# An attention layer on eight cores: split fp32r matmuls replaced by plain fp32 ones on half of the array

## The chip, the cores and the metric

One Trainium2 chip, all 8 cores, one launch. Every core runs the same program on its own 256 of the 2048 query rows. No core talks to another. The metric is the device time of the slowest core, in microseconds (us); the time before is the median of 3 runs.

## What is computed

x is (1, 2048, 128); 16 heads of 64; everything is float32.

```python
qkv = (x @ qkv_w.T).reshape(1, 2048, 3, 16, 64)
q, k = rope(q), rope(k)                      # halves of 32: t1*c - t2*s, t1*s + t2*c
scores = einsum('bhqd,bhkd->bhqk', q, k) / 8
kb = -max(bias_p, .01) * log1p(max(bias_a, .01) * |k - q|)
attn = softmax(scores + kb)
x = layernorm(x + (attn @ v) @ out_w.T)
x = layernorm(x + x @ sign(weight).T)
```

## The kernel before, in words

**Work and order.** A core has 256 queries (two tiles of 128, `qt`) against 2048 keys (16 blocks of 128) for 16 heads. The program is written out by hand, engine by engine, with semaphores; nothing is scheduled for it. Heads are taken in pairs for projection and rotation (a pair fills 128 partitions with its 2 x 64 features) and one at a time for the attention itself.

**The loop.** `for k in range(SLOTS)`: 64 slots, four to a head; a slot covers four key blocks for both query tiles. In a slot TensorE does: eight transposes of the exponentials (`transpose`, L460), four score matmuls for a unit five slots ahead (`score(k + LOOK)`, L446), eight matmuls of the transposed exponentials of the slot before with x (`times_x(k - 1)`, L471 and L473), and in some slots an output projection (`project_out`, L485), a key projection of a later pair (`project`, L424 to L426), or a product M of a pair (L417). 24 key chunks, 6 query projections and 6 M products are placed so; 8 key chunks and more come ahead of the loop.

**Split fp32r.** An fp32r matmul keeps part of a float32 value, so each operand is kept as a high and a low part. Keys: `k_hl[h]` holds the high part of head h's 64 features in partitions 0 to 63 and the low part in 64 to 127; `q_hl[h]` holds high queries doubled and low queries doubled, so two full-height matmuls per 512 keys (`part` 0 and 1) sum all the products. The parts are made after the rotation (ScalarE rounds, L820; GpSimd subtracts, L377) and carried into `k_hl` and `q_hl` by SyncE's transfers (`stack`, L266 and L269: six for each head).

**No V.** The kernel multiplies the exponentials with x itself, split into `x_hi` and `x_lo`, and then with M = wv.wo of the head (64-row matmuls L417, `m_sb`). The transposed exponentials `pT` need a high part (ScalarE, `split_high`, L837) and then a low part (VectorE, `split_low`, L665, which waits for the high one): two passes over each 128x512 tile.

**Rotation of a pair (from pair 2 on).** ScalarE empties the projections into `raw` (L778, L782); four transfers (`rotate`, L260) bring the swapped 32-row groups into `rot`; GpSimd does two multiplications and an addition (L369, L371, L372), and the subtraction of L377. `raw` and `rot` are rings of two pairs, so a projection into them waits until the `stack` transfers of the pair two before have landed (L770 to L776).

**The bias.** `toe` holds a row of the bias shifted by one for each partition (`toeplitz`, L303: one 1088 KB transfer per head). VectorE adds it to the scores and takes the extreme in one instruction (L644); L655 joins the two halves; ScalarE takes the exponential (L829). SyncE's queue is served in order: `toeplitz(2*pair)`, `stack_pair(pair, 0)`, `rotate(pair+1)`, `toeplitz(2*pair+1)`, `stack_pair(pair, 1)`; each `toeplitz` and `stack_pair` waits until the head that used the buffer is done (`biased`).

**Ahead of the loop.** VectorE reduces the angles (L553 to L564), ScalarE takes sines, 16 transfers spread the two tables over the partitions (`table_move`, L217), pairs 0 and 1 are projected straight and swapped (L409), rotated mostly on VectorE (L594 to L612), split, and stacked; the bias rows (16 partitions x 2304) go through two ScalarE instructions (L796, L798), out to memory and back as `toe`.

Of the kernel before, what the change touches and what calls it, by code (L numbers as in the profile page):

```python
# [7 lines left out]
F32 = mybir.dt.float32  # L18
F32R = mybir.dt.float32r
# [4 lines left out]
P = 128  # L24
S = 2048
# [11 lines left out]
EXT = W + WQ  # L37
TOE = S + P
ROW = TOE + P
SCALE = 1.0 / float(np.sqrt(D))  # L40
EPS = 1e-5
BIG = 3.0e38
GROUPS = 4
SLOTS = H * GROUPS
HALVES = H * QT * 2
EARLY = 2
LOOK = 5
TABLE_DMAS = 16
# [17 lines left out]
def projection_slots():  # L66

    work = {}
    for pair in range(2, NPAIR):
        s = GROUPS * (2 * pair - 5)  # L70


        slots = range(-EARLY, 5 - EARLY) if pair == 2 else (s, s + 1, s + 3, s + 4, s + 5)
        for slot, job in zip(slots, [("Q", pair)] + [("K", pair, c) for c in range(4)]):
            work[slot] = job
        work[GROUPS * (2 * pair - 2) + 3] = ("M", pair)
    return work


def rounding_slots():  # L80

    work = {}
    for pair in range(2, NPAIR):
        s = GROUPS * (2 * pair - 4)
        for half, slot in enumerate((s + 3, s + 6) if pair == 2 else (s + 4, s + 7)):
            work.setdefault(slot, []).append((pair, half))
    return work


def layer(nc, a):  # L90
    with ExitStack() as ctx:
# [6 lines left out]
        def sem(name):  # L98
            return ctx.enter_context(nc.semaphore(name))


        xT_hi, xT_lo = sb("xT_hi", [P, S], F32R), sb("xT_lo", [P, S], F32R)
        x_hi, x_lo = sb("x_hi", [P, NB, DM], F32R), sb("x_lo", [P, NB, DM], F32R)
        wk_hi, wk_lo = sb("wk_hi", [P, H * D], F32R), sb("wk_lo", [P, H * D], F32R)
        wq = sb("wq", [P, H * D])
        xqT = sb("xqT", [P, Q])
        wv = sb("wv", [D, H, DM])
        wo = sb("wo", [D, H, DM])
        m_sb = sb("m", [P, 2, 2, DM])
        rope_t = sb("rope_t", [P, 2, 4 * EXT])  # L110
        sin_t, cos_t = rope_t[:, 0], rope_t[:, 1]
        raw = [sb(f"raw{b}", [P, 4, EXT]) for b in range(2)]
        rot = [sb(f"rot{b}", [P, 4, EXT]) for b in range(2)]
        k_hl = [sb(f"k_hl{h}", [P, S], F32R) for h in range(2)]
        q_hl = [sb(f"q_hl{h}", [P, 2, Q], F32R) for h in range(2)]
        toe = [sb(f"toe{h}", [P, ROW]) for h in range(2)]
        prob_all = sb("prob", [P, 4 * S])
        prob = [prob_all[:, b * S:b * S + S] for b in range(4)]
        pT = [sb(f"pT{b}", [P, 4, 2, QT, P], F32R) for b in range(2)]
        o_part = sb("o_part", [P, Q])  # L120
        o_sum = [sb(f"o_sum{b}", [P, Q]) for b in range(2)]
        y = sb("y", [P, QT, DM])
        ident = sb("ident", [P, P])
        neg_max_h = sb("neg_max_h", [P, 4, 2])
        neg_max = sb("neg_max", [P, 4])
        row_sum = sb("row_sum", [P, RING, QT])
        inv_sum = sb("inv_sum", [P, RING, QT])
        freq_c = sb("freq_c", [P, 1])
        warm = sb("warm", [P, 1])
        a_c = sb("a_c", [H, 1])  # L130
        p_c = sb("p_c", [H, 1])


        sc_ps = psum("sc_ps", [P, 4, BANK])
        tr_ps = [psum(f"tr_ps{b}", [P, 4, P]) for b in range(2)]
# [4 lines left out]
        nsin_q, cos_even, sin_q, cos_odd, ang, turns, t_hi, t_lo = (  # L140
            prob_all[:, n * EXT:n * EXT + EXT] for n in range(8))
        half_s = t_hi
        w_first = prob_all[:, 8 * EXT + S + H * D:8 * EXT + S + H * D + 4 * P].rearrange("p (n c) -> p n c", n=4)
        w_second = o_part[:].rearrange("p (n c) -> p n c", n=2)
        xT_raw = prob_all[:, 8 * EXT:8 * EXT + S]
        wk_raw = prob_all[:, 8 * EXT + S:8 * EXT + S + H * D]
        x_raw = toe[1][:, 0:S].rearrange("p (b d) -> p b d", b=NB)
        bias_row = toe[0][0:H, 0:ROW]


        end = rope_t[:, 0]
# [7 lines left out]

        fw_raw = end[:, 5 * Q:5 * Q + DM]  # L160


        table_in, xT_in, wk_in, x_in = sem("table_in"), sem("xT_in"), sem("wk_in"), sem("x_in")
        w_first_in, w_second_in, xqT_in, wq_in = (
            sem(n) for n in ("w_first_in", "w_second_in", "xqT_in", "wq_in"))
        vo_in, small_in, y_in, ident_in, fw_in = (
            sem(n) for n in ("vo_in", "small_in", "y_in", "ident_in", "fw_in"))
        dve_step = sem("dve_step")
        angles, sines, tables, tab_in = sem("angles"), sem("sines"), sem("tables"), [sem(f"tab_in{n}") for n in range(2)]
        params, logs, rows_done, rows_out = sem("params"), sem("logs"), sem("rows_done"), sem("rows_out")  # L170
        in_lo = sem("in_lo")
        toe_in = [sem(f"toe_in{h}") for h in range(2)]
        rot_in = [[sem(f"rot_in{b}_{n}") for n in range(2)] for b in range(2)]
        k_in, q_in = [sem(f"k_in{h}") for h in range(2)], [sem(f"q_in{h}") for h in range(2)]

        k_in_first = [sem(f"k_in_first{n}") for n in range(3)]
        q_in_first = [sem(f"q_in_first{n}") for n in range(3)]
        first_turned, first_added, first_hi, first_lo = (
            sem(n) for n in ("first_turned", "first_added", "first_hi", "first_lo"))

        second_added, second_hi, second_lo = sem("second_added"), sem("second_hi"), sem("second_lo")
        rope_step, k_turned, k_hi_done, k_lo_done = sem("rope_step"), sem("k_turned"), sem("k_hi_done"), sem("k_lo_done")
        proj_done, proj_out = sem("proj_done"), sem("proj_out")
        scored, biased, max_done, exp_done = sem("scored"), sem("biased"), sem("max_done"), sem("exp_done")
        transposed, hi_done, lo_done = sem("transposed"), sem("hi_done"), sem("lo_done")
        pv_done, o_copied, o_added = sem("pv_done"), sem("o_copied"), sem("o_added")
        out_done, inv_done, y_added = sem("out_done"), sem("inv_done"), sem("y_added")
        fin_step, stats_done, var_done, std_done = sem("fin_step"), sem("stats_done"), sem("var_done"), sem("std_done")
# [5 lines left out]
        slot_job, slot_rounds = projection_slots(), rounding_slots()  # L194
        jobs = []
        for pair in range(2):
            jobs += [("Q", pair), ("QR", pair)]
            for c in range(4):
                jobs += [("K", pair, c), ("KR", pair, c)]
        SCORE_BANK_JOBS = len(jobs)  # L200
        jobs += [("M", 0), ("M", 1)]
        FIRST = len(jobs)
        jobs += [slot_job[k] for k in sorted(slot_job)]
        IN_LOOP = FIRST + EARLY
        number = {job: n for n, job in enumerate(jobs)}

        def projected(pair, half):

            return number[("KR" if pair < 2 else "K", pair, 2 * half + 1)] + 1

        def turned(pair, half):

            return 2 * (pair - 1) + half
# [7 lines left out]
        def half_cols(t, half):  # L221
            return t[:, 2 * half:2 * half + 2]
# [706 lines left out]
```

## Time and profile before

| | before |
|---|---|
| median of 3 runs | 367.83 us (366.94 to 368.79) |
| profiled execution: span of its slowest core (core 3) | 366.7 us |
| spans of the eight cores in it | 351.9 to 366.7 us |
| TensorE matmul busy | 284.2 us, 77% |
| VectorE busy | 236.6 us, 65% |
| ScalarE busy | 194.4 us, 53% |
| GpSimd busy | 147.6 us, 40% |
| bytes moved | 54.24 MB |

The profile is of one execution on its slowest core. "Busy" of TensorE is modelled from overlapping records, so the distance from one matmul's start to the next says more than its length. The granted TensorE clock is given as a share of 2.4 GHz.

### The profile page before, as it was taken

To read this page: it belongs to the slowest core of one execution; us is meant where nothing else is said; L and a number is where in the kernel's file an instruction comes from. 1 tells how busy PE (TensorE), PEld (TensorE's weight loads), DVE (VectorE), ACT (ScalarE), POOL (GpSimd) and SP (SyncE) were. 2 spreads that over 40 slices of the span, in tenths; PEclk is the share of its full clock that TensorE was granted. 3 is DMA by queue.
4 is the path that set the end of the run, shared out by engine and by line. 5 is a ranking of instruction groups with operands and counts; after the bars stand their busy time and mean duration, and the time that the engine had idled before them with its cause. 6 is when DMAs were issued, how large, how long until landed. Compare 5 with 4: busy or idle time off the path is not lost.

```text
span 366.7 us, 4552 instructions; the slowest of 8 cores (351.9 to 366.7 us)
## 1 busy us (share of the span) xinstructions
PE 284.2 (77%) x1506; PEld 232.0 (63%) x1506; DVE 236.6 (65%) x407; ACT 194.4 (53%) x297; POOL 147.6 (40%) x65
## 2 busy tenths in 40 slices
PE   0678035798599958996699669992999599999882
PEld 0333023577488837885688558881888488878771
DVE  0992999472677744768377336774476588777654
ACT  1294334472567625863477346643586457576640
POOL 0051293006960495239620991179222972000000
PEclk9998756898699998999899979997699989999997
DMA  7998548998739991799177943898278967770000
GB/s 182 296 200 180 143 87 177 263 177 208 136 55 202 227 177 45 181 199 218 21 188 181 204 87 122 169 227 143 54 175 186 190 144 164 162 128 1 2 0 14
DMA packets 34663, 54.24 MB, mean 148 GB/s; under 512 B 19760, under 2 KB 20784, under 8 KB 32304
## 3 DMA queue, kind: packets, MB, share of 16 engines
q1 hardware_dynamic: 33824, 51.33, 64.5%
q0 software_dynamic: 384, 1.18, 1.6%
q10 hardware_dynamic: 432, 1.44, 1.6%
q8 instruction: 12, 0.20, 0.3%
q14 instruction: 11, 0.09, 0.1%
HBM read 23.25 MB, written 0.28 MB: 64 GB/s over the span
## 4 chain that ended last, share of the span: by engine, by line
PE 26%; DMA 23%; SPq 20%; DVE 13%; ACT 7%; issue 5%; POOL 4%; DVEq 0%; ACTq 0%; POOLq 0%
DMA q_hl_t<-raw_t 11%; SPq L269 10%; PE tr_ps L460 7%; PE o_ps L471 6%; PE sc_ps L446 6%; SPq L260 5%; SPq L266 3%; DMA rot_t<-raw_t 3%; DMA k_hl_t<-raw_t 3%; PE o_ps L473 3%; ACT prob_t L829 3%; DMA prob_t<-positions 2%; DMA rope_t_t<-prob_t 2%; DMA toe_t<-rows 2%; ACT pT_t L837 2%
## 5 line engine op out<-in xcount | busy, mean ns | idle before, releaser
L665 DVE TENSOR_TENSOR pT_t<-tr_ps,pT_t 128x512 fp32r<-128x512 f32 x128 | 83.1, 686 | 77.2 <-ACT pT_t L837 76.8
L471 PE MATMUL o_ps<-pT_t,x_hi_t 128*128 128x512 f32 x256 | 97.6, 413 | 15.8 <-DVE o_sum_t L673 15.4
L837 ACT ACTIVATE pT_t<-tr_ps 128x512 fp32r<-128x512 f32 x128 | 70.4, 596 | 61.4 <-PE tr_ps L460 61.0
L446 PE MATMUL sc_ps<-k_hl_t,q_hl_t 128*128 128x512 f32 x256 | 82.6, 449 | 11.8 <-DMA k_hl_t<-raw_t 8.5
L644 DVE CUSTOM_DVE_ANT_0 prob_t<-sc_ps,toe_t 128x1024 f32<-128x1024 f32 x64 | 77.9, 1217 | 8.9 <-DMA toe_t<-rows 4.7
L460 PE MATMUL tr_ps<-ident_t,prob_t 128*128 128x128 f32 x512 | 72.9, 288 | 6.2 <-DVE pT_t L665 5.1
L473 PE MATMUL o_ps<-pT_t,x_lo_t 128*128 128x256 f32 x256 | 73.9, 288 | 0.0
L460 PEld LDWEIGHTS tr_ps<-ident_t,prob_t 128*128 128x128 f32 x512 | 63.1, 149 | 13.3 <-DVE pT_t L665 6.1
L471 PEld LDWEIGHTS o_ps<-pT_t,x_hi_t 128*128 128x128 f32 x256 | 50.3, 197 | 30.2 <-issue 18.3
L369 POOL TENSOR_TENSOR raw_t<-raw_t,rope_t_t 128x1152 f32<-128x1152 f32 x13 | 34.9, 2685 | 84.6 <-DMA rot_t<-raw_t 77.5
L829 ACT ACTIVATE prob_t<-prob_t,neg_max_t 128x2048 f32<-128x2048 f32 x32 | 64.3, 2008 | 1.5 <-DVE neg_max_t L655 1.4
L446 PEld LDWEIGHTS sc_ps<-k_hl_t,q_hl_t 128*128 128x128 f32 x256 | 48.1, 209 | 21.2 <-DMA k_hl_t<-raw_t 12.5
L473 PEld LDWEIGHTS o_ps<-pT_t,x_lo_t 128*128 128x128 f32 x256 | 50.6, 198 | 2.5
L377 POOL TENSOR_TENSOR raw_t<-raw_t,rot_t 128x1152 f32<-128x1152 f32 x13 | 34.6, 2659 | 43.6 <-ACT rot_t L820 43.1
L371 POOL TENSOR_TENSOR rot_t<-rot_t,rope_t_t 128x1152 f32<-128x1152 f32 x13 | 35.7, 2744 | 0.0
L372 POOL TENSOR_TENSOR raw_t<-raw_t,rot_t 128x1152 f32<-128x1152 f32 x13 | 35.3, 2717 | 0.5
L820 ACT ACTIVATE rot_t<-raw_t 128x1152 fp32r<-128x1152 f32 x13 | 15.1, 1163 | 31.4 <-POOL raw_t L372 31.4
L424 PE MATMUL pj_ps<-xT_hi_t,wk_hi_t 128*128 128x512 f32 x24 | 10.4, 433 | 13.4 <-ACT raw_t L778 13.4
L673 DVE TENSOR_TENSOR o_sum_t<-o_ps,o_part_t 128x256 f32<-128x256 f32 x16 | 6.8, 424 | 17.5 <-ACT o_part_t L843 17.4
L655 DVE TENSOR_TENSOR neg_max_t<-neg_max_h_t 128x1 f32<-128x1 f32 x32 | 16.3, 511 | 1.1
L424 PEld LDWEIGHTS pj_ps<-xT_hi_t,wk_hi_t 128*128 128x128 f32 x24 | 4.8, 198 | 16.6 <-issue 14.5
L782 ACT ACTIVATE raw_t<-pj_ps 128x512 f32<-128x512 f32 x24 | 14.5, 604 | 1.0 <-PE pj_ps L426 1.0
(95 smaller groups left out, 217.4 us busy)
## 6 DMA issues: line engine op xcount, KB each, us to landing
toe_t<-rows SPq DMA_DIRECT2D x16, 1088.0 KB, 8.3
k_hl_t<-rot_t SPq DMA_DIRECT2D x15, 512.0 KB, 10.3
k_hl_t<-raw_t SPq DMA_DIRECT2D x15, 512.0 KB, 10.9
rot_t<-raw_t SPq DMA_DIRECT2D x48, 144.0 KB, 2.9
q_hl_t<-rot_t SPq DMA_DIRECT2D x30, 64.0 KB, 9.4
q_hl_t<-raw_t SPq DMA_DIRECT2D x30, 64.0 KB, 9.0
rope_t_t<-prob_t SPq DMA_DIRECT2D x8, 144.0 KB, 6.8
rope_t_t<-prob_t POOLq DMA_DIRECT2D x8, 144.0 KB, 6.3
```

Source lines behind the costliest of these rows:

```text
L269: sp.dma_start(q_hl[h][D * to:D * to + D, part, WQ * b0:WQ * b1].bitcast(F32) .rearrange("p (b w) -> p b w", w=WQ), rows[:, :, W:EXT]).the ...
L369: nc.gpsimd.tensor_tensor(r, r, table_half(cos_t, half), ALU.mult).then_inc(rope_step, 1)
L371: then(nc.gpsimd.tensor_tensor(t, t, table_half(sin_t, half), ALU.mult))
L372: return lambda: nc.gpsimd.tensor_tensor(r, r, t, ALU.add).then_inc(k_turned, 1)
L446: mm = nc.tensor.matmul(sc_ps[:, b], q_hl[h][:, part, P * qt:P * qt + P], k_hl[h][:, b * BANK:b * BANK + BANK], start=(part == 0), stop=(p ...
L460: mm = nc.tensor.transpose(tr_ps[qt][:, j, :], prob[c % 4][:, k0:k0 + P], ident[:])
L471: nc.tensor.matmul(o_ps[:, 0:2 * Q], x_hi[:, b, :], pT[k % 2][:, j].rearrange("p a t q -> p (a t q)"), start=(b == 0), stop=False)
L473: mm = nc.tensor.matmul(o_ps[:, 0:Q], x_lo[:, b, :], pT[k % 2][:, j, 0].rearrange("p t q -> p (t q)"), start=False, stop=(b == NB - 1))
L644: vec.tensor_tensor_reduce(prob[c % 4][:, HALF * half:HALF * half + HALF], sc_ps[:, 2 * half:2 * half + 2].rearrange("p a b -> p (a b)"), ...
L665: vec.tensor_tensor(pT[k % 2][:, :, 1, qt, :], tr_ps[qt][:], pT[k % 2][:, :, 0, qt, :].bitcast(F32), ALU.subtract).then_inc(lo_done, 1)
L829: sca.activation(prob[c % 4], prob[c % 4], ACT.Exp, bias=neg_max[:, c % 4:c % 4 + 1], scale=-1.0, accum_out=row_sum[:, s % RING, qt:qt + 1 ...
L837: sca.activation(pT[k % 2][:, :, 0, qt, :], tr_ps[qt][:], ACT.Copy).then_inc(hi_done, 1)
```

## The change

Every fp32r operand and every split goes away; all matmuls are plain float32.

- Scores: the rotated pair in `raw` is used directly. For each 512 keys there is a 64-row matmul for head 0 (partitions 0 to 63) and one for head 1 (partitions 64 to 127), in turn. `k_hl`, `q_hl`, `stack`, the roundings (L820) and the subtractions (L377) are gone. `raw` is a ring of 3.
- V is projected (`V` jobs: four 128x128 matmuls each, four jobs for a pair) into `v_sb`, a ring of 4 pairs; M is gone. P^T V is a matmul with 64 stationary columns for each head: head 0 writes partitions 0 to 63 of `o_ps`, head 1 partitions 64 to 127, in turn.
- A step covers both heads, one query tile, 1024 keys: 32 steps in place of 64 slots, with the transposes in four groups (`t`) of four. Each transposed tile is copied once, the even ones by ScalarE, the odd ones by VectorE.
- Output: one matmul (128 columns of `o_sb`, 256 columns of `wo` with the other head's half zero) for each unit of a pair and a query tile.
- Rotary tables: nine matmul jobs with a 0/1 selection spread the tables, no transfers; GpSimd rotates pairs 1 to 7 (three instructions for each half), VectorE pair 0. The bias rows lie on 128 partitions x 288; each `toe` is fetched in two halves, four buffers.

```diff
-            def score(i):
-                n, qt, half = i // 4, i // 2 % 2, i % 2
-                if i >= 2:
-                    pe.wait_ge(biased, i - 1)
-                for part in range(2):
-                    for b in (2 * half, 2 * half + 1):
-                        mm = nc.tensor.matmul(sc_ps[:, b], q_hl[h][:, part, P * qt:P * qt + P],
-                                              k_hl[h][:, b * BANK:b * BANK + BANK], start=(part == 0), stop=(part == 1))
+            def score(i):
+                u, half = i // 2, i % 2
+                pair, qt = u // 2, u % 2
+                if i:
+                    pe.wait_ge(biased, 2 * i)
+                k = raw[pair % K_RING]
+                for c in range(2):
+                    for h in range(2):
+                        rows = slice(D * h, D * h + D)
+                        mm = nc.tensor.matmul(sc_ps[:, 2 * h + c],
+                                              k[rows, qt, HALF:HK],
+                                              k[rows, half, W * c:W * c + W], start=True, stop=True)
...
-            def times_x(k):
-                for j in range(4):
-                    nc.tensor.matmul(o_ps[:, 0:2 * Q], x_hi[:, b, :],
-                                     pT[k % 2][:, j].rearrange("p a t q -> p (a t q)"), start=(b == 0), stop=False)
-                    mm = nc.tensor.matmul(o_ps[:, 0:Q], x_lo[:, b, :],
-                                          pT[k % 2][:, j, 0].rearrange("p t q -> p (t q)"),
-                                          start=False, stop=(b == NB - 1))
+            def times_v(t):
+                pe.wait_ge(copied[t % 2], t // 2 + 1)
+                for b in range(2):
+                    n = 8 * half + 2 * g + b
+                    for h in range(2):
+                        mm = nc.tensor.matmul(o_ps[D * h:D * h + D, 0:P], v_sb[pair % V_RING][:, n, D * h:D * h + D],
+                                              pT[:, t % PT_RING, b, h, :], start=(n == 0), stop=(n == NB - 1))
...
+                elif kind == "V":
+                    for i in range(4):
+                        b = 4 * job[2] + i
+                        mm = nc.tensor.matmul(bank[:, P * i:P * i + P], xT[:, P * b:P * b + P],
+                                              wv[:, P * job[1]:P * job[1] + P], start=True, stop=True)
+                else:
+                    rows = slice(32 * job[1], 32 * job[1] + 32)
+                    pick, table = (sel, cos_q) if kind == "TC" else (sel_sin, sin_q)
+                    mm = nc.tensor.matmul(bank, pick[rows, :], table[rows, 0:W], start=True, stop=True)
...
+    for pair in range(2, NPAIR):
+        for c in range(4):
+            work[4 * (pair - 2) + c, "a"] = ("V", pair, c)
+    for pair in range(3, NPAIR):
+        s = 4 * pair - 11
+        for at, job in zip(((s, "b"), (s, "c"), (s + 1, "c"), (s + 2, "b"), (s + 2, "c")),
+                           [("Q", pair)] + [("K", pair, c) for c in range(4)]):
+            work[at] = job
...
+            for j in range(STEPS):
+                transpose(4 * j)
+                transpose(4 * j + 1)
+                if j:
+                    times_v(4 * j - 2)
+                    times_v(4 * j - 1)
+                done += at_place(j, "a")
+                score(j + LOOK)
+                if j and j % 2 == 0:
+                    project_out(j // 2 - 1, done)
+                    outs += 1
+                done += at_place(j, "b")
+                transpose(4 * j + 2)
+                transpose(4 * j + 3)
+                times_v(4 * j)
+                times_v(4 * j + 1)
+                done += at_place(j, "c")
...
-            for k in range(SLOTS):
-                s, g = k // GROUPS, k % GROUPS
-                if g == 1 and s:
-                    add_output(s - 1)
-                split_low(k, 0)
-                split_low(k, 1)
-                bias_and_maximum(k + LOOK)
+            for j in range(STEPS):
+                copy_transposed(4 * j + 1)
+                out = j // 2 - 1 if j and j % 2 == 0 else None
+                if out is not None:
+                    copy_output(out)
+                else:
+                    invert(j // 2)
+                bias_and_maximum(j + LOOK, 0)
+                copy_transposed(4 * j + 3)
+                if out is not None:
+                    residual(out, 0)
+                bias_and_maximum(j + LOOK, 1)
+                if out is not None:
+                    residual(out, 1)
...
+            for j in range(STEPS):
+                copy_transposed(4 * j)
+                if (j - 1, "c") in loop_job:
+                    empty(loop_job[j - 1, "c"])
+                if j % 2:
+                    exponential((j + 1) // 2, 1)
+                if (j, "a") in loop_job:
+                    empty(loop_job[j, "a"])
+                if (j, "b") in loop_job:
+                    empty(loop_job[j, "b"])
+                copy_transposed(4 * j + 2)
+                if j % 2 == 0:
+                    exponential(j // 2 + 1, 0)
```

The loop over `STEPS` stands three times: TensorE's, VectorE's, ScalarE's. A job at a place writes the bank `pj_ps`, which the output projection uses too, so `at_place` waits until VectorE has added the last output (`pe.wait_ge(y_added, 2 * outs)`) and `project` until ScalarE has emptied the last job.

Ahead of its loop TensorE now does in order: Q and K of pair 0 straight and swapped, two jobs that transpose the V weights, nine table jobs, then seven projections, `score(0)`, three V jobs, `score(1)`, three V jobs, `score(2)`, and the five projections of pair 2.

## Rows read from the trace of the kernel before

**Rows 1.** The page: span, engines, granted clock by slice of the span.
```profile
span 366.7 us, 4552 instructions; the slowest of 8 cores (351.9 to 366.7 us)
PE 284.2 (77%) x1506; PEld 232.0 (63%) x1506; DVE 236.6 (65%) x407; ACT 194.4 (53%) x297; POOL 147.6 (40%) x65
PEclk9998756898699998999899979997699989999997
```
**Rows 2.** Busy by window: PE, PEld, DVE, ACT, POOL; clock, DMA share, GB/s.
```profile
200.00:230.00 30.00, 23.51 (x124) 19.70 (x123) 15.27 (x30) 15.40 (x24) 20.17 (x8) 0.89 0.62 137
310.00:350.00 40.00, 38.06 (x242) 33.35 (x241) 29.88 (x59) 23.99 (x38) 0.00 (x0) 1.00 0.40 75
```
**Rows 3.** The chain that ended last, in the loop: start, length, what.
```profile
206.87 9.78 DMA q_hl_t<-raw_t
218.27 1.71 PE tr_ps L460 x8
...
334.48 0.87 PE tr_ps L460 x8
335.35 0.93 PE sc_ps L446 x4
...
337.70 0.87 PE tr_ps L460 x8
```
**Rows 4.** TensorE in order of time, plain float32 projections: start, length.
```profile
23.10 1.02 PE L422 MATMUL sc_ps<-prob_t 128*128 128x512 f32 x2
23.96 1.02 PE L409 MATMUL sc_ps<-prob_t,o_part_t 128*128 128x512 f32 x2
```
**Rows 5.** TensorE in order of time around the 64-row M product.
```profile
315.82 0.28 PE L473 MATMUL o_ps<-pT_t,x_lo_t 128*128 128x256 f32 x1
316.02 0.71 PE L417 MATMUL pj_ps<-wo_t,wv_t 64*128 64x128 f32 x4
316.66 1.10 PE L460 MATMUL tr_ps<-ident_t,prob_t 128*128 128x128 f32 x8
...
319.80 0.28 PE L473 MATMUL o_ps<-pT_t,x_lo_t 128*128 128x256 f32 x1
319.92 0.27 PE L460 MATMUL tr_ps<-ident_t,prob_t 128*128 128x128 f32 x1
```
**Rows 6.** Groups by shape: busy us, mean ns | idle before, releasers.
```profile
L665 DVE TENSOR_TENSOR pT_t<-tr_ps,pT_t 128x512 fp32r<-128x512 f32 x128 | 83.1, 686 | 77.2 <-ACT pT_t L837 76.8
L644 DVE CUSTOM_DVE_ANT_0 prob_t<-sc_ps,toe_t 128x1024 f32<-128x1024 f32 x64 | 77.9, 1217 | 8.9 <-DMA toe_t<-rows 4.7 <-issue 3.0 <-PE sc_ps L446 1.1
L837 ACT ACTIVATE pT_t<-tr_ps 128x512 fp32r<-128x512 f32 x128 | 70.4, 596 | 61.4 <-PE tr_ps L460 61.0
L829 ACT ACTIVATE prob_t<-prob_t,neg_max_t 128x2048 f32<-128x2048 f32 x32 | 64.3, 2008 | 1.5 <-DVE neg_max_t L655 1.4
L371 POOL TENSOR_TENSOR rot_t<-rot_t,rope_t_t 128x1152 f32<-128x1152 f32 x13 | 35.7, 2744 | 0.0
L409 PE MATMUL sc_ps<-prob_t 128*128 128x512 f32 x16 | 8.3, 677 | 0.0
L597 DVE TENSOR_TENSOR raw_t<-raw_t,rot_t 128x1152 f32<-128x1152 f32 x1 | 1.4, 1358 | 0.0
```
**Rows 7.** The chain that ended last, ahead of the loop.
```profile
28.20 7.63 DMA rope_t_t<-prob_t
...
63.12 7.62 DMA toe_t<-rows
```
**Rows 8.** In order of time: the end of the angles, the first sine.
```profile
17.61 0.46 DVE L564 TENSOR_SCALAR prob_t<-prob_t 128x576 f32<-128x576 f32 x1
18.10 0.69 ACT L790 ACTIVATE prob_t<-prob_t 128x576 f32<-128x576 f32 x1 [0.22 <-DVE prob_t L564]
```
**Rows 9.** TensorE in order of time: the loop's first transposes, its last product.
```profile
68.94 1.03 PE L460 MATMUL tr_ps<-ident_t,prob_t 128*128 128x128 f32 x8
...
356.18 0.28 PE L473 MATMUL o_ps<-pT_t,x_lo_t 128*128 128x256 f32 x1
```

More of the change, by code:

```diff
@@ L63, in two_pi_parts, with loop_jobs @@
     return parts, float(np.float32(rest))
-def projection_slots():
+FIRST = [("Q", 0), ("QR", 0)] + [(kind, 0, c) for c in range(4) for kind in ("K", "KR")]
+WV = [("WV", 0), ("WV", 1)]
+TABLES = [("TQ",)] + [(kind, c) for c in range(4) for kind in ("TC", "TS")]
+BEFORE_S = [
+    [("Q", 1)] + [("K", 1, c) for c in range(4)] + [("V", 0, 0), ("V", 0, 1)],
+    [("V", 0, 2), ("V", 0, 3), ("V", 1, 0)],
+    [("V", 1, 1), ("V", 1, 2), ("V", 1, 3)],
+]
+AFTER_S = [("Q", 2)] + [("K", 2, c) for c in range(4)]
+def loop_jobs():
     work = {}
     for pair in range(2, NPAIR):
[L70 to L86, printed above, removed]
+        for c in range(4):
[5 more added lines that the diff above has]
+            work[at] = job
     return work
@@ L142, in layer @@
         half_s = t_hi
[L143 to L151, printed above, removed]
+        tq_rhs = scratch[:, 6 * EXT:6 * EXT + 2 * Q]
@@ L160, in layer @@
         fw_raw = end[:, 5 * Q:5 * Q + DM]
[L163 to L169, printed above, removed]
@@ L308, in _ @@
[L308 to L317 removed]
+                    sp.dma_start(half_of(rot, half)[32 * r:32 * r + 32],
+                                 half_of(raw[pair % K_RING], half)[32 * src:32 * src + 32]
+                                 ).then_inc(rot_in[half], 16)
@@ L318, in _ @@
+            for half in range(2):
+                rotate(1, half)
             for pair in range(1, NPAIR):
-                toeplitz(2 * pair)
-                stack_pair(pair, 0)
+                for h in range(2):
+                    for far in (False, True):
+                        toeplitz(pair, h, far)
                 if pair + 1 < NPAIR:
@@ L500, in _ @@
                 project(job)
-            pe.wait_ge(proj_out, FIRST)
-            pe.wait_ge(in_lo, 3)
             pe.wait_ge(ident_in, 16)
-            for i in range(LOOK):
+            pe.wait_ge(wv_in, 32)
+            for job in WV:
+                project(job)
+            pe.wait_ge(sel_in, 64)
+            pe.wait_ge(sel_done, 2)
+            pe.wait_ge(cosines, 6)
+            pe.wait_ge(sines, 6)
+            for job in TABLES:
+                project(job)
+            pe.wait_ge(wk_in, 32)
@@ new lines, in copy_transposed @@
+            def copy_transposed(t):
+                act.wait_ge(transposed, t + 1)
+                if t >= PT_RING:
+                    act.wait_ge(pv_done, t - PT_RING + 1)
+                sca.activation(pT[:, t % PT_RING], tr_ps[t % 2][:], ACT.Copy).then_inc(copied[t % 2], 1)
+            for group in BEFORE_S:
+                for job in group:
+                    empty(job)
+            exponential(0, 0)
+            exponential(0, 1)
+            for job in AFTER_S:
+                empty(job)
```

793 lines of the change are left out of this document (326 added, 467 removed).

## The prediction
> **What bounds the kernel now.** I read the page first [rows 1]: TensorE is busy 77% of the span, VectorE 65%, ScalarE 53%, and the granted clock dips from time to time. An average hides two regimes, so the windows came next [rows 2]. From 310 to 350 us TensorE works 38.06 of 40 us at a granted clock of 1.00, that is 2.4 GHz: TensorE sets the pace. From 200 to 230 it works 23.51 of 30 at 0.89, a mixture of stretches at 2.4 and at 1.2 GHz. The chain says why [rows 3]: around 207 it runs through a transfer of 9.78 us of the stacked queries, and the transposes after it take 1.71 us for eight where they take 0.87 in the undisturbed stretch. TensorE stood waiting for the stack, and its clock was at the lower level when it came back. A slot there begins 3.22 us after the one before (334.48 to 337.70).
>
> So the loop, 68.94 to 356.29 (the last start, 356.18, and 0.11 of streaming [rows 9]), is 287 us for 64 slots, where 64 of 3.22 are 206. The difference, 81, is projections, outputs and M products (24 chunks of three matmuls, some 0.69 each; 16 outputs, 0.43; six M, 0.72; six Q, 0.43; together 30) and some 50 us of waiting for transfers and of slow clock after it. Ahead of the loop lie 69 us, behind it 10.4.
>
> **The price of a plain float32 matmul.** L409 has 16 records for the eight projections of pair 0 [rows 6], two for a matmul. Two records of 512 columns take 23.96 - 23.10 = 0.86 us at the full clock [rows 4], so 0.43 a record, and 0.86 a matmul. Time follows the columns: the four records of 128 columns in M at 0.107 make 0.43, and the two switches around them the rest (below). A 64-row matmul costs what a 128-row one does. What the trace can't show is what two 64-row matmuls in different halves of the array do to each other, since M's all lie on partitions 0 to 63. Two bounds: they queue (cost 1.0), or a record of one head runs beside a record of the other (cost near 0.5). The records go A A B B A A B B. In order, and with one record at a time for each half, that is five record times for eight, not four. The same question stands for P^T V with two 64-column halves.
>
> **TensorE in the new loop**, full clock, queued against paired:
> - Scores: 29 calls in the loop (32 less 3) of four matmuls: 29 x 3.44 = 99.8; paired 29 x 5 x 0.43 = 62.4.
> - P^T V: 512 matmuls of 128 columns x 0.215 = 110.1; paired, 64 runs of eight matmuls in nine record times of 0.1075 = 61.9.
> - Transposes: 512 as before x 0.109 [rows 3] = 55.7.
> - V: 24 jobs x 0.86 = 20.6. K: 20 x 0.86 = 17.2. Q: five x 0.43 = 2.2. Outputs: 16 of 256 columns, 0.43 = 6.9.
> - Switches between whole array and half array. Without M the transpose starts 0.12 after the last product; with it 316.66 - 315.82 = 0.84 [rows 5]. 0.84 - 0.12 - 0.43 = 0.29 for in and out, 0.145 each. A step changes shape five or six times (transposes, P^T V, V, scores, transposes, P^T V): 184 in all, 26.7.
>
> Sum: 253.6 paired, 339.9 queued (the table's two terms differ by 37.4 and 48.2). The Trainium skill (TensorE: Matmul & The Clock Gate, Part 3) says that matmuls in separate strips of the array run at the same time; by it the loop would go by the first sum, and no run here shows it. The skill (TensorEngine Tiling, Key Properties) also has a rule against this change: a change of tiling mode drains the engine. By that rule each step pays for its shapes; the trace agrees, with the 0.145 above.
>
> Handovers: in the undisturbed window 1.94 of 40 us were idle [rows 2], 5%. I take 12 on 253.6. It includes a wait that the change adds: a K job at place c of an even step must wait for the last residual on VectorE, which stands behind both bias instructions (about 4 us after the scores, where TensorE arrives after 2), once a pair: five times 2. Queued behind it on TensorE are the next transposes, for which both copying engines wait. With queued matmuls TensorE arrives later, and I take 8.
>
> Loop: 266 paired, 348 queued.
>
> **The other engines in a step** (8.3 us paired). VectorE: two bias instructions of 1.3 with their accumulator reads, two copies for which L665's 0.69 is the upper bound and L837's 0.60 the near one, 0.5 for the maxima, 0.5 for outputs: 4.8. ScalarE: two copies 1.2, one exponential 2.2, emptying 1.4: 4.8. GpSimd: six instructions of 2.7 for a pair, 16.2 of 33 us [rows 6]. All are below TensorE. So the halved copying (128 passes over transposed tiles, before 256) is worth nothing by itself while TensorE needs over 5 us a step. Were TensorE free, VectorE at 4.8 would be next, 154 us for the loop. The stack transfers (six a head), the rounding and the subtraction were behind the 50 us of waits; keys of a pair are now due three or more steps after their projection ends. Left between them are eight rotate transfers, 4 to 8 us, and 16.2 of GpSimd, against five steps, 40 us. SyncE's queue has a toe wait ahead of each rotate, but that head's bias is done a step before the projections begin. So I cost these at nothing; if the slack were gone, it would cost the old waits of up to 8 us a pair.
>
> **Ahead of the loop.** The tables no longer go through 16 transfers (7.63 of landing alone) and the first toe, which landed at 70.7 [rows 7], no longer stands behind stacks: its rows are short (288 columns) and ready near 13, plus some 6 and 8 for out and back. The angles end at 18.07 and sines begin then [rows 8]; sines, 2.5 and cosines, 2, after ScalarE's 12 emptied projections, to 25; nine table jobs 7.7, to 32.5. Then seven projections 5.5, score(0) 2.15, its two bias instructions 2.6, score(1) at 42.7, bias to 47.8, score(2) to 50, Q and K of pair 2, 3.9, emptied by 54.5. VectorE rotates pair 0 beside the tables, 12 instructions of half L597's 1.36 each [rows 6]. Loop from 55, or 59 queued. Against 69 that is 14 or 10 less. For its bounds I take 48 and 65.
>
> **The sum.** Before 55 + loop 266 + end 10.4 = 331.4 as a span. The profiled span before is 366.7, 1.1 under the median of 367.83, so 332.5; I say 333. Queued: 59 + 348 + 10.4 + 1.1 = 418.5.
>
> **The rivals.**
> - *Both kinds pair* (my forecast): 333. Own range 298 (no price for switches, handovers only, perfect pairing: scores 49.9, P^T V 55.0, loop 218, with 60 to 65 ahead) to 352 (each step 0.6 longer). For it: the two matmuls use different partitions of the operands and different banks or partitions of the result, and a 64-row matmul at the full price leaves half the array idle. Against: nothing in the trace shows it. Chance 0.64.
> - *Only one kind pairs.* Scores alone: loop 266 + 48 = 314, with 55 ahead 381. P^T V alone: 303 with 59, 374. Slower, by 2 to 3%. The 64-column halves share their rows and so the moving side, which the scores don't; each record is only 0.107 long, with a weight load of its own. Chance 0.11.
> - *They queue.* TensorE takes 0.86 us for a score matmul where it took 0.23 in fp32r (four in 0.93 [rows 3]) and gets nothing back for the empty half: 418, slower by 14%. Price 86 over the forecast; it decides as soon as 41% of it is left, (368 - 333) / 86. For it: the only 64-row records on view run strictly one after another. Chance 0.20.
> - *Pairing holds, but a wait takes the gain.* The chain score, bias, bias, next score: 2.15 + 4.8 + the transposes ahead of it, under 8.3; if it came out at 9.3 a step, 32 more, 365, no change. Chance 0.05.
>
> **How the numbers follow.** A difference of 0.5% is about what a measurement of this kernel can tell. Faster: 0.64 and a little of the last case, 0.66. Same: 0.04. Slower: 0.11 + 0.19 = 0.30. The range takes the first case, the second and fourth, and the lowest of the third (a queue with some overlap): 298 to 405.
>
> **What would show it.** Right: score records of the two heads start in pairs, eight in about 2.15 us, and eight P^T V matmuls in about 1.0; a step lasts 8 to 8.6 us; the first loop transposes begin near 55; no long TensorE wait on transfers, granted clock near 1.00; VectorE and ScalarE at 55 to 60% of a step. Wrong: a score call of 3.4 us and P^T V runs of 1.7, steps over 10.5; or gaps in TensorE that end on the bias or on a copy.

## The result, and the profile after

The changed kernel takes 339.19 us (median of 4, 336.5 to 340.48) against 368.31 for the kernel before: ratio 0.917, interval 0.910 to 0.924. The forecast was 333, range 298 to 405. Run again on another chip, beside later experiments, it took 334.09, ratio 0.904 (0.899 to 0.909). Some executions of several of these kernels ran slower with one die at a lower granted clock; every ratio and difference below is of the others.

The page of the profiled execution, whose time was 339.25 us, on its slowest core:

```profile
span 336.6 us, 5636 instructions; the slowest of 8 cores (330.6 to 336.6 us)
PE 288.7 (86%) x2204; PEld 193.6 (58%) x2204; DVE 179.0 (53%) x341; ACT 157.9 (47%) x235; POOL 113.8 (34%) x50
PEclk9975698899999999999999999999999999999995
DMA packets 12858, 31.03 MB, mean 92 GB/s; under 512 B 2720, under 2 KB 5920, under 8 KB 12832
```

Against [rows 1]: TensorE is as busy as it was (288.7 us, before 284.2) in 30 us less, and its clock no longer dips once the loop is 2 us old. The bytes fell from 54 to 31 MB. Windows of each kernel, columns as in [rows 2]; the first is of the kernel before, the second of the changed one:

```profile
100.00:300.00 200.00, 171.56 (x968) 146.63 (x968) 124.15 (x228) 113.17 (x174) 108.49 (x42) 0.93 0.71 152
```
```profile
100.00:300.00 200.00, 185.04 (x1522) 126.62 (x1519) 110.61 (x208) 93.80 (x132) 77.01 (x30) 1.00 0.34 84
```

TensorE stood idle 28 of 200 us before and 15 after, and the granted clock rose from 0.93 to 1.00. TensorE in order of time through one step of the changed kernel:

```profile
204.49 1.16 PE L317 MATMUL pj_ps<-wv_t,xT_t 128*128 128x128 f32 x8
205.57 1.99 PE L346 MATMUL sc_ps<-raw_t 64*128 64x512 f32 x8
207.49 1.12 PE L313 MATMUL pj_ps<-xT_t,wk_t 128*128 128x512 f32 x2
208.46 1.04 PE L362 MATMUL tr_ps<-ident_t,prob_t 128*128 128x128 f32 x8
209.42 1.09 PE L377 MATMUL o_ps<-pT_t,v_t 128*64 128x128 f32 x16
210.45 1.13 PE L313 MATMUL pj_ps<-xT_t,wk_t 128*128 128x512 f32 x2
...
214.49 1.99 PE L346 MATMUL sc_ps<-raw_t 64*128 64x512 f32 x8
216.41 0.70 PE L386 MATMUL pj_ps<-wo_t,o_sb_t 128*128 128x256 f32 x2
216.94 1.04 PE L362 MATMUL tr_ps<-ident_t,prob_t 128*128 128x128 f32 x8
```

Read starts, not lengths. Eight score records of 512 columns pass in 1.92 us (205.57 to 207.49); at 0.43 each, one after another, they would need 3.44. Sixteen P^T V records pass in 1.03; one after another they would need 1.72. A narrow window over the first of these calls shows two records within 0.70, and one alone is 0.59 to 0.69 long, so the two began together:

```profile
205.57 0.70 PE L346 MATMUL sc_ps<-raw_t 64*128 64x512 f32 x2
```

The table jobs ahead of the loop show it most openly: four 32-row records, which lie on four different groups of partitions, start within 0.02 us. They are the four cosine jobs, and in the queue a sine job (`sel_sin`) for the same partitions as the one before it stands between each two of them.

```profile
29.74 1.21 PE L328 MATMUL tr_ps<-pT_t,sel_t 32*128 32x512 f32 x1
29.75 1.21 PE L328 MATMUL pj_ps<-pT_t,sel_t 32*128 32x512 f32 x1
29.76 1.23 PE L328 MATMUL sc_ps<-pT_t,sel_t 32*128 32x512 f32 x2
```

The ends of the loop, where [rows 9] had 68.94 and 356.18:

```profile
65.17 1.01 PE L362 MATMUL tr_ps<-ident_t,prob_t 128*128 128x128 f32 x6 [0.69 <-ACT raw_t L657]
...
324.52 1.97 PE L377 MATMUL o_ps<-pT_t,v_t 128*64 128x128 f32 x32
```

The second group's last record begins at 326.2, so the loop lasts 261 us (287 before). The spans differ by 30.1: 26.2 in the loop, 3.8 ahead of it, 0.1 at the end.

The two measurements of the changed kernel, 339.19 and 334.09, differ by 5 us, and the traces show part of it. In the first, the granted clock was 0.81 from 51.5 to 66.7 us while TensorE worked:

```profile
52.00:66.00 14.00, 11.71 (x50) 7.11 (x49) 8.44 (x10) 8.58 (x13) 11.57 (x5) 0.81 0.53 171
```

The other cores have such a stretch too, of 10 to 15 us; in the trace of the second run no core has one, and on its slowest core the loop begins at 62.2 and lasts 259. What set off the stretch isn't shown.

### The profile page after: what moved, and what is told of

Same layout as the page of the kernel before. It is cut to its first block and busy times, and to the rows that moved or that the text cites. A ratio compares the mean times of both kernels' runs of the same rounds, so it can differ in the third digit from the quotient of the medians.

```text
span 336.6 us, 5636 instructions; the slowest of 8 cores (330.6 to 336.6 us)
## 1 busy us (share of the span) xinstructions
PE 288.7 (86%) x2204; PEld 193.6 (58%) x2204; DVE 179.0 (53%) x341; ACT 157.9 (47%) x235; POOL 113.8 (34%) x50
## 5 line engine op out<-in xcount | busy, mean ns | idle before, releaser
L690 ACT ACTIVATE pT_t<-tr_ps 128x512 f32<-128x512 f32 x64 | 38.1, 595 | 90.7 <-PE tr_ps L362 90.4
L377 PE MATMUL o_ps<-pT_t,v_t 128*64 128x128 f32 x1024 | 69.8, 279 | 0.0
L346 PE MATMUL sc_ps<-raw_t 64*128 64x512 f32 x256 | 64.1, 619 | 1.6 <-DVE neg_max_h_t L522 1.6
L541 DVE COPY pT_t<-tr_ps 128x512 f32<-128x512 f32 x64 | 44.0, 688 | 37.0 <-PE tr_ps L362 36.7
L377 PEld LDWEIGHTS o_ps<-pT_t,v_t 128*64 128x64 f32 x1024 | 54.6, 136 | 10.6 <-issue 10.6
L298 POOL TENSOR_TENSOR raw_t<-raw_t,rot_t 128x1152 f32<-128x1152 f32 x14 | 36.8, 2630 | 1.1
L346 PEld LDWEIGHTS sc_ps<-raw_t 64*128 64x128 f32 x256 | 22.2, 187 | 20.9 <-issue 17.8
L313 PE MATMUL pj_ps<-xT_t,wk_t 128*128 128x512 f32 x44 | 25.4, 661 | 8.6 <-DVE y_t L564 8.6
L317 PE MATMUL pj_ps<-wv_t,xT_t 128*128 128x128 f32 x208 | 30.2, 288 | 2.3 <-DVE y_t L564 2.3
L317 PEld LDWEIGHTS pj_ps<-wv_t,xT_t 128*128 128x128 f32 x208 | 25.4, 193 | 7.3 <-issue 3.8
L313 PEld LDWEIGHTS pj_ps<-xT_t,wk_t 128*128 128x128 f32 x44 | 7.1, 196 | 16.9 <-DVE y_t L564 9.8
```

What stands on the lines that cost most here:

```text
L298: nc.gpsimd.tensor_tensor(r, r, t, ALU.add).then_inc(k_added, 1)
L313: mm = nc.tensor.matmul(bank, w, xT[:, W * job[2]:W * job[2] + W], start=True, stop=True)
L317: mm = nc.tensor.matmul(bank[:, P * i:P * i + P], xT[:, P * b:P * b + P], wv[:, P * job[1]:P * job[1] + P], start=True, stop=True)
L346: mm = nc.tensor.matmul(sc_ps[:, 2 * h + c], k[rows, qt, HALF:HK], k[rows, half, W * c:W * c + W], start=True, stop=True)
L377: mm = nc.tensor.matmul(o_ps[D * h:D * h + D, 0:P], v_sb[pair % V_RING][:, n, D * h:D * h + D], pT[:, t % PT_RING, b, h, :], start=(n == 0 ...
L541: vec.tensor_copy(pT[:, t % PT_RING], tr_ps[t % 2][:]).then_inc(copied[t % 2], 1)
```

## The experiments

Each was timed beside the kernel before on the same chip, and the ratios are to that one. The three reorderings and the doubled copies shared a chip; the scores on one half, P^T V on one half, the repeated changed kernel and the four edits together shared another; the last four (both on one half, the stack transfers cut, the maximum, the residuals) a third. "The changed kernel" is the one run in the second group (334.09, ratio 0.904) unless said otherwise; between chips, ratios are the fairer comparison.

**Order of the score matmuls**, by head and not in turn.

```diff
-                for c in range(2):
-                    for h in range(2):
+                for h in range(2):
+                    for c in range(2):
```

> Only the order of the four score matmuls changes: both matmuls of head 0, then both of head 1. The changed kernel has record starts 7 ns apart in pairs, four pairs for eight records, 1.92 us a call. If it is the two halves of the array that run beside each other, neighbours in the queue must lie in different halves: here only the records at the change of head can meet, a call takes about 3.2 to 3.6 us, 1.3 to 1.7 more, and 29 calls give 38 to 49 us: 377 to 388. If instead a 64-row matmul is simply cheaper than a full one, in whatever order, the time stays at 339.

Measured 334.97 us, ratio 0.915 (0.907 to 0.923), between the 0.904 and the 0.917 of the changed kernel. A call still takes 1.93, so for the scores the order makes no difference. Copied from its trace:

```profile
153.14 1.99 PE L346 MATMUL sc_ps<-raw_t 64*128 64x512 f32 x8
155.07 0.70 PE L386 MATMUL pj_ps<-wo_t,o_sb_t 128*128 128x256 f32 x2
```

**Order of the P^T V matmuls**, likewise, and **both** together.

```diff
-                for b in range(2):
-                    n = 8 * half + 2 * g + b
-                    for h in range(2):
+                for h in range(2):
+                    for b in range(2):
+                        n = 8 * half + 2 * g + b
```

> Only the order of the four P^T V matmuls of a group changes: both blocks of head 0, then both of head 1. Halves that pair only as neighbours: eight matmuls, now 1.02 us, take 1.5 to 1.8 us; 64 runs give 31 to 50 us: 370 to 389. Cheap by shape alone: 339.

> Both reorderings. My queued case forecast 418 for this; from the measured 339 plus the two effects above 408 to 435. If TensorE is not what binds the changed kernel, the two together give less than their sum, since one hides behind the other engines.

Measured 335.88 (0.917; 0.908 to 0.927) and 337.22 (0.919; 0.912 to 0.926). P^T V by head still pairs, but not quite for nothing: a run takes 1.07 where it took 1.02, some 3 us over 64 runs.

```profile
151.82 1.15 PE L377 MATMUL o_ps<-pT_t,v_t 128*64 128x128 f32 x16
152.89 1.16 PE L317 MATMUL pj_ps<-wv_t,xT_t 128*128 128x128 f32 x8
```

All three of my expectations fell: I had taken it that only neighbours in the queue can pair. What remained was either that each half of the array has a stream of records of its own, or that half-size matmuls are cheap in any place. The next two kernels tell these apart by leaving order alone and taking the second half away.

**Scores on one half.**

```diff
-                        rows = slice(D * h, D * h + D)
+                        rows = slice(0, D)
```

> Both score matmuls of a step take their rows from partitions 0 to 63, so head 1's scores are computed from head 0's features (its output is head 0's attention applied to head 1's V); count, size and destination banks stay. My theory after the two reorderings made no difference: each half of the array has its own stream of records, served beside the other whatever the order in the queue. Then, with one half only, eight records follow one another at 0.43: a call takes 3.5 us in place of 1.92, 29 calls give 46 more, 380 to 388. Rival: two records of a 64-row matmul run together in the array wherever they lie; then 339 stays.

Measured 387.69 us, ratio 1.049 (1.042 to 1.056): 53.6 more than the changed kernel. From its trace, the last five records of a call and what follows:

```profile
149.78 2.31 PE L346 MATMUL sc_ps<-raw_t 64*128 64x512 f32 x5
152.01 1.12 PE L313 MATMUL pj_ps<-xT_t,wk_t 128*128 128x512 f32 x2
```

Five records take 2.23, 0.43 each and a switch. The pairing is one of halves. A little more than the expected 46 came, of which 9 lie ahead of the loop (it begins at 70.9, before the edit 62.2): three dearer calls, and a granted clock of 0.50 from 61.5 to 68.3.

**P^T V on one half**, with `o_ps` of head 1 in columns 128 to 255 of the same partitions.

```diff
-                        mm = nc.tensor.matmul(o_ps[D * h:D * h + D, 0:P], v_sb[pair % V_RING][:, n, D * h:D * h + D],
+                        mm = nc.tensor.matmul(o_ps[0:D, P * h:P * h + P], v_sb[pair % V_RING][:, n, D * h:D * h + D],
...
-                vec.tensor_copy(o_sb[u % 2][:], o_ps[:, 0:P]).then_inc(o_copied, 1)
+                for h in range(2):
+                    vec.tensor_copy(o_sb[u % 2][D * h:D * h + D, :], o_ps[0:D, P * h:P * h + P]).then_inc(o_copied, 1)
```

> P^T V of head 1 goes to partitions 0 to 63 too, in other columns of the same bank, and is copied down afterwards by a second small copy; the arithmetic is unchanged. Streams for each half: eight matmuls take 1.72 plus the switch, 1.9 us in place of 1.02; 64 runs give 56 more, and 16 small copies of 0.3 us: 390 to 400. Rival, cheap by shape: 339 to 344.

Measured 376.2 us, ratio 1.018 (1.011 to 1.026), 42 more where 56 and more were expected. Its trace:

```profile
149.84 1.96 PE L377 MATMUL o_ps<-pT_t,v_t 128*64 128x128 f32 x16
151.73 1.20 PE L362 MATMUL tr_ps<-ident_t,prob_t 128*128 128x128 f32 x8
```

A run takes 1.89 in place of 1.02, as expected; 64 of them are 56. Most of the other 14 are waits that the slower TensorE no longer met: those for the residual fell from 10.9 to 4.2, those for copies from 5.8 to none.

**Both on one half**, the queued rival made real.

> Scores and P^T V both confined to one half of the array (head 1's scores from head 0's features). This is the prediction's queued rival made real; it forecast 418. From 334 and the two single effects, 54 and 43, the sum is 431; since waits (some 20 in the changed kernel's loop) are eaten when TensorE gets slower, I expect 420 to 431. A sum well under that would mean that something other than TensorE sets part of the loop.

Measured 436.01 us, ratio 1.189 (1.182 to 1.196), 5 over the top of what I expected. Its loop lasts 353 us, the prediction's queued loop was 348; ahead of it lie 70.9 us where the prediction had 59, again with a granted clock of 0.50 from 61.4 to 68.2.

**The changed kernel again**, for the baseline.

> The changed kernel once more, as the baseline on this chip: ratio 0.917 to the kernel before, 336 to 340.

334.09 us, as given above: 2 us under the expected 336 to 340.

**Each transposed tile copied twice**, by the engine that copies it once, with a semaphore between the two.

```diff
+                vec.tensor_copy(pT[:, t % PT_RING], tr_ps[t % 2][:]).then_inc(once[1], 1)
+                dve.wait_ge(once[1], t // 2 + 1)
                 vec.tensor_copy(pT[:, t % PT_RING], tr_ps[t % 2][:]).then_inc(copied[t % 2], 1)
...
+                sca.activation(pT[:, t % PT_RING], tr_ps[t % 2][:], ACT.Copy).then_inc(once[0], 1)
+                act.wait_ge(once[0], t // 2 + 1)
                 sca.activation(pT[:, t % PT_RING], tr_ps[t % 2][:], ACT.Copy).then_inc(copied[t % 2], 1)
```

> Every transposed tile is copied twice by its engine, so 256 passes over 128x512 as before the change; nothing else changes. My theory: TensorE binds, the 128 extra passes (0.6 us on ScalarE, 0.69 on VectorE, two of each a step) lie in idle time of both engines: 339 to 345, at most 2% more. Rival, that the halved copying is what brought the gain: 32 steps x 1.3 us = 42 more, 375 to 380.

Measured 360.3 us (357.59 to 361.71), ratio 0.981 (0.971 to 0.992). Between 0.915, which the reorderings gave on this chip, and 0.981 lie 24 us: four times what I allowed, and more than half of the rival's 42. Busy time and idle time ahead of TensorE's projections, first in the changed kernel, then in this one (columns as in [rows 6]; L313 is L314 and L317 is L318 there):

```profile
L317 PE MATMUL pj_ps<-wv_t,xT_t 128*128 128x128 f32 x208 | 30.2, 288 | 2.3 <-DVE y_t L564 2.3
L313 PE MATMUL pj_ps<-xT_t,wk_t 128*128 128x512 f32 x44 | 25.4, 661 | 8.6 <-DVE y_t L564 8.6
```
```profile
L318 PE MATMUL pj_ps<-wv_t,xT_t 128*128 128x128 f32 x208 | 32.5, 304 | 16.3 <-DVE y_t L567 10.6 <-ACT raw_t L660 5.6
L314 PE MATMUL pj_ps<-xT_t,wk_t 128*128 128x512 f32 x44 | 26.5, 685 | 12.2 <-DVE y_t L567 12.2
```

The wait for the residual went from 10.9 (8.6 before the K jobs at place c, where the prediction had found it, and 2.3 before V jobs at place a) to 22.8 us, and another 5.6 came for an emptied bank. Nine of the pauses are 2.3 to 2.5 us long, and six of the nine were followed by records at twice the spacing. In this kernel's trace the projection comes 2.44 us late and the eight transposes after it take 1.85 where they took 0.97:

```profile
170.21 1.30 PE L314 MATMUL pj_ps<-xT_t,wk_t 128*128 128x512 f32 x2 [2.44 <-DVE y_t L567]
171.30 1.91 PE L363 MATMUL tr_ps<-ident_t,prob_t 128*128 128x128 f32 x8
173.15 1.71 PE L378 MATMUL o_ps<-pT_t,v_t 128*64 128x128 f32 x16
```

The granted clock from 100 to 250 us was 0.93 on this, the slowest core, and 0.93 to 0.99 on the others; in the changed kernel it was 1.00 on all. VectorE was busy under 60% there: it had the time, but not at the moments TensorE asked. The edit also puts a semaphore wait between the two copies; its share of the 24 us wasn't measured apart.

**The stack transfers of the kernel before cut** to 4 columns of each block for pairs 1 to 7; most keys and queries of these pairs are stale.

```diff
+                wk_cut, wq_cut = (4, 4) if cut else (W, WQ)
...
-                             .rearrange("p (b w) -> p b w", w=W), rows[:, :, 0:W]).then_inc(keys_in, 16)
+                             .rearrange("p (b w) -> p b w", w=W)[:, :, 0:wk_cut], rows[:, :, 0:wk_cut]).then_inc(keys_in, 16)
...
-                                 .rearrange("p (b w) -> p b w", w=WQ), rows[:, :, W:EXT]).then_inc(queries_in, 16)
+                                 .rearrange("p (b w) -> p b w", w=WQ)[:, :, 0:wq_cut],
+                                 rows[:, :, W:W + wq_cut]).then_inc(queries_in, 16)
```

> The kernel before, with every stack transfer of pairs 1 to 7 cut to 4 columns of each block, so most of those keys and queries are stale; TensorE's work is untouched. The prediction put some 50 us of the loop down to waiting for transfers and slow clock after it. If the stack transfers are the cause, most of it goes: 320 to 335. Rival: the waits are those of the chain rotate, GpSimd, rounding, subtraction and of SyncE's order, with the bytes a small part: 350 to 368.

Measured 330.45 us, ratio 0.899 (0.893 to 0.906). The number of transfers and of packets (34663), their order and waits are as they were; only bytes went (54.2 to 36.2 MB). Its window:

```profile
100.00:300.00 200.00, 194.49 (x1181) 167.33 (x1181) 163.28 (x284) 136.15 (x211) 111.27 (x42) 1.00 0.39 99
```

TensorE's idle time is down from 28 to 5.5 of 200 us, its clock back at 1.00. The loop takes 249 us, 38 less. The old kernel without these bytes is as fast as the changed one.

**The maximum as a tensor_scalar.**

```diff
-                vec.tensor_tensor(neg_max[:, u % 2, h:h + 1], neg_max_h[:, u % 2, h, 0:1],
-                                  neg_max_h[:, u % 2, h, 1:2], ALU.min).then_inc(max_done, 1)
+                vec.tensor_scalar(neg_max[:, u % 2, h:h + 1], neg_max_h[:, u % 2, h, 0:1],
+                                  neg_max_h[:, u % 2, h, 1:2], None, ALU.min).then_inc(max_done, 1)
```

> The changed kernel with the maximum as one tensor_scalar in place of a tensor_tensor. If the 0.72 us it takes on average (0.2 alone) is a wait behind GpSimd, it falls to 0.2 and about 16 us of VectorE go; TensorE's waits for VectorE's copies (7.5 us) with it: 324 to 330 against 334 for the changed kernel. Rival: VectorE has slack, no change.

Measured 323.24 us, ratio 0.882 (0.877 to 0.887), against 0.904, a little under the expected 324. The instruction, in the kernel before, in the changed kernel and here:

```profile
L655 DVE TENSOR_TENSOR neg_max_t<-neg_max_h_t 128x1 f32<-128x1 f32 x32 | 16.3, 511 | 1.1
```
```profile
L529 DVE TENSOR_TENSOR neg_max_t<-neg_max_h_t 128x1 f32<-128x1 f32 x32 | 23.1, 723 | 1.1
```
```profile
L529 DVE TENSOR_SCALAR neg_max_t<-neg_max_h_t 128x1 f32<-128x1 f32 x32 | 6.9, 214 | 1.1
```

The mean of 0.72 is made of two kinds. Of the 32 in the changed kernel, the 19 that no GpSimd instruction overlaps take 0.16 each; the 13 that start while GpSimd runs end within 0.02 us of the end of a GpSimd instruction, and take up to 2.59. In order of time, one of each kind:

```profile
88.43 0.16 DVE L529 TENSOR_TENSOR neg_max_t<-neg_max_h_t 128x1 f32<-128x1 f32 x1
...
107.37 2.62 POOL L294 TENSOR_TENSOR raw_t<-raw_t,rope_t_t 128x1152 f32<-128x1152 f32 x1 [0.99 <-DMA rot_t<-raw_t]
107.41 2.59 DVE L529 TENSOR_TENSOR neg_max_t<-neg_max_h_t 128x1 f32<-128x1 f32 x1
```

The tensor_scalar takes 0.21 everywhere. It saves 16 us of VectorE and 8 to 11 of the kernel: TensorE's wait for the copies of transposed tiles (7.5 us in the changed kernel) disappears.

**Both residuals ahead of the second bias instruction.**

```diff
                 if out is not None:
                     residual(out, 0)
+                    residual(out, 1)
                 bias_and_maximum(j + LOOK, 1)
-                if out is not None:
-                    residual(out, 1)
```

> The changed kernel with both residuals ahead of VectorE's second bias instruction. TensorE's wait before the K job at place c, 10.9 us in five times, shrinks by a bias instruction each, 5 x 1.3: 6 us, 326 to 330 against 334. Rival: the second bias, now 0.35 later in every other step, gives it back in the next score call: 333 to 336.

Measured 326.97 us, ratio 0.892 (0.887 to 0.897): within the expected 326 to 330, and by the ratios 1.3% under the changed kernel. The wait before the K jobs, which was 8.6 us and not the 10.9 of my expectation, is down to 2.3.

**Four edits together**: the last two, the bias parameters' wait moved behind the first five angle instructions, and V in two 64-column halves. The last of them:

```diff
-                        mm = nc.tensor.matmul(bank[:, P * i:P * i + P], xT[:, P * b:P * b + P],
-                                              wv[:, P * job[1]:P * job[1] + P], start=True, stop=True)
+                        for part in range(2):
+                            keys = slice(P * b + D * part, P * b + D * part + D)
+                            mm = nc.tensor.matmul(bank[D * part:D * part + D, P * i:P * i + P], xT[:, keys],
+                                                  wv[:, P * job[1]:P * job[1] + P], start=True, stop=True)
```

> Four edits on the changed kernel. The bias parameters' wait moves behind the first five angle instructions, so those no longer wait for the transfer that lands at 12.7 (3 to 3.5 us earlier loop). The maximum is one tensor_scalar instead of a tensor_tensor (it took 0.72 on average, up to 2.3, while GpSimd works; 0.2 without: up to 15 us of VectorE, perhaps 3 to 6 on the path). Both residuals come ahead of the second bias instruction, so the K job at place c waits less (10.9 us in all now, 6 to 9 of it saved). V is projected in two 64-column halves, so the shape doesn't switch between P^T V and V (0.2 us each, 24 times: 5). Together 17 to 23: 316 to 322. Rival, TensorE has slack for none of it since other waits take over: 330 to 339.

Measured 313.22 us, ratio 0.848 (0.841 to 0.855), 6% faster than the changed kernel, under the expected 316 to 322 and the fastest here. Its window, and TensorE's first records of the loop:

```profile
100.00:300.00 200.00, 197.07 (x1873) 138.44 (x1871) 112.41 (x235) 104.27 (x147) 69.54 (x27) 1.00 0.30 81
```
```profile
60.34 1.09 PE L364 MATMUL tr_ps<-ident_t,prob_t 128*128 128x128 f32 x8 [0.69 <-ACT raw_t L658]
```

TensorE is idle 3 of 200 us. The loop takes 239 us, where the bare sum of its records (below, with V at 1.00) is 237.

## Why the prediction was nearly right, point by point

**The price of a record** held: 0.43 us for 512 columns, 0.107 for 128, two for a matmul, at 64 rows as at 128.

**Pairing** held, for scores and for P^T V, and the one-half kernels show that it is the cause. The detail failed: I counted five record times for eight because I let records pass only in queue order. Each half is served by itself, so it is four, for the scores in either order. That made scores 29 x 1.72 = 49.9 in place of 62.4 and P^T V 55.0 in place of 61.9, 19 us too dear in all.

**The switches** are dearer than 0.145 in most places. From the starts above, a group costs over its records, with the change of shape into it and out of it: transposes 0.10, P^T V 0.16, scores 0.21, V 0.23, K 0.10, outputs 0.10. Times 64, 64, 29, 24, 20 and 16: 32, where I had 26.7. The rule that a change of shape drains the engine, which the prediction took from the Trainium skill (TensorEngine Tiling, Key Properties), agrees with this, and with the V halves: a V job that keeps P^T V's shape has medians of 1.00 in place of 1.09.

The bare sum of the loop is then 64 x 0.97 + 64 x 1.02 + 29 x 1.92 + 24 x 1.09 + 20 x 0.96 + 5 x 0.54 + 16 x 0.53 = 240 us; I had 253.6. (My queued sum, 339.9, was also added up wrong: its terms give 339.2.)

**The waits** were mis-sized the other way: 21 us (261 less 240), where I allowed 12. The wait for the residual at place c was foreseen at 10 and is 8.6; 2.3 more stand before V jobs, where I had none. What I missed is the rest, 7.5 of it for VectorE's copies. Its cause is the maximum: a one-column instruction that took 0.51 on average in the kernel before and 0.72 here, and 2.28 beside a GpSimd instruction ahead of the loop. I read it as work (0.5 a step), and most of it was a wait: the copies' 7.5 are gone with it. The two errors, 14 us too much for the records and 9 too little for the waits, nearly cancel, and that is luck: loop 266 foreseen, 261 measured.

**That halved copying is worth nothing** was wrong. I argued from shares of a step. Doubling the copies cost 24 us, though each engine had idle time for them. With that, most of the change's gain is gone: 0.981 to the kernel before.

**What the waits of the old kernel were** held, and is shown for the bytes of the stack: 38 us of the loop, of the some 50 that the prediction put down to waits and slow clock. So the change's gain is not in TensorE's arithmetic. The bare loops are near each other (by the prediction's own sum, 206 + 30 = 236 before; 240 now), and so are the whole ones without the stack's bytes (249 and 261); the new kernel keeps pace only because its halves pair, and it needs no such transfers.

**Ahead of the loop** I had 55 and it is 65 on the profiled core, the largest single miss and just outside the bound of 65 that I gave (62.2 in the second run). The first step that slipped is the angles: VectorE's queue has the bias parameters' wait ahead of them, and that transfer landed at 12.7, so they began at 12.84, not at 9.2.

```profile
12.71 0.15 DVE L470 TENSOR_SCALAR a_c_t<-a_c_t 128x1 f32<-128x1 f32 x1 [12.71 <-DMA p_c_t<-bias_p]
12.84 0.51 DVE L475 TENSOR_SCALAR pT_t<-pT_t,freq_c_t 128x576 f32<-128x576 f32 x1
...
36.59 1.19 PE L310 MATMUL tr_ps<-xqT_t,wq_t 128*128 128x256 f32 x2 [3.70 <-ACT rope_t_t L641]
37.58 1.91 PE L313 MATMUL tr_ps<-xT_t,wk_t 128*128 128x512 f32 x2
...
57.14 2.39 PE L346 MATMUL sc_ps<-raw_t 64*128 64x512 f32 x8 [1.60 <-DVE neg_max_h_t L522]
```

The second is in the other rows. The tables and a wait of 3.7 us for the last of them to be emptied take 8.8 us (from 27.76) where 7.7 were counted, and then the projections take 1.70 for two records where 0.86 was counted: TensorE runs at a granted clock of 0.50 until 42.3. The third is again the maximum (2.28 us beside GpSimd), which held back the second bias instruction and so score(2); that one began at 57.1, not 47.8. The last is the stretch at 0.81. In sum: 10 more ahead, 5 less in the loop, and 2.65 us of the time lie outside the span where the kernel before gave 1.1.

**The rivals.** Queued: forecast 418, measured 436, and its loop 353 for 348; most of the miss is ahead of the loop. Only scores paired: forecast 381, measured 376. Only P^T V paired: 374 and 388. The wait as a bound: no score call in the loop waited for the bias in the changed kernel's trace, so this chain never bound; the other waits cost 9 more than allowed, not 32. One more sum was off: the low end of the forecast's own range, a loop of 218 with 60 to 65 ahead, adds up to 290 to 295 and not 298.

**Still open**: how much of the 24 us for doubled copies would remain with the two waits mended, which of angles and V halves gives what of `combined` (not run alone), and what the halved copying would be worth in the old kernel, which without the stack's bytes ran its loop in 249 us with all its copies.

## What to carry to other kernels

Before trusting a loop's sum, ask of each pause not how busy the other engine is but when in its queue the awaited instruction stands; here a residual behind a bias instruction and a one-column maximum were worth 6% together with two small edits. In this kernel a matmul on half the array costs as much as a whole one unless the other half has its own stream at the same time; the order inside the batch then costs nothing for the scores and 0.05 us a run for P^T V. And look for what a change lets go: the old kernel without 18 MB of its transfers is as fast as the new one, whose matmuls take no less of TensorE than the old ones did.

## What the runs showed that I had not expected

- Matmuls on different halves pair whatever their order within a batch: 334.97, 335.88 and 337.22 us for three orders against 334 to 339; only P^T V by head is a little slower, 1.07 us a run in place of 1.02. On one half of the array alone as many matmuls of the same sizes take 436.
- A tensor_tensor of one column on VectorE took 2.28 us while GpSimd ran a 2.6 us instruction, and ended when that one ended; with GpSimd idle it took 0.16. The same minimum as a tensor_scalar takes 0.21 either way.
- A pause of TensorE is not always paid for in clock. With the copies doubled, six of nine pauses of 2.3 to 2.5 us were followed by records at the lower level, 1.2 GHz, and three were not; the pause of 3.7 us ahead of the loop was; the changed kernel's pauses of up to 1.7 us in the loop were not.
- All eight cores kept a granted clock of 1.00 from 70 to 290 us with TensorE busy 217 of the 220 (`combined`); ahead of the loop the first run of the changed kernel had 0.81 for 10 to 15 us on every core.
